# SyncE's order of loads and stores in the edge passes of a graph layer

**Profiler page.** The page is one execution under the profiler, slowest core; times in us unless marked ns, Lnnn a source line. Parts: engine busy times, 40 slices in busy tenths (PEclk is TensorE's granted clock), DMA queues, the critical chain, the costliest instruction groups (busy, mean ns, idle before and its releaser), DMA issues. The chain is left out here.

```text
span 2218.4 us, 51633 instructions
## 1 busy us (share of the span) xinstructions
PE 1938.9 (87%) x9037; PEld 1183.7 (53%) x9038; DVE 1583.0 (71%) x2653; ACT 1342.2 (61%) x4751; POOL 1182.3 (53%) x1200
## 2 busy tenths in 40 slices
PE   5889999999999999398999999999999964399896
PEld 2346555565555555143565555555565534266564
DVE  7768887888888888465888888888888866522221
ACT  1228888787888888122588888788788843121111
POOL 3245655565665656143665656565565534155554
PEclk9999999999999999599999999999999975599999
DMA  5668888888888888565888888888888848523332
GB/s 174 171 201 250 251 254 253 242 257 245 261 250 246 253 249 260 167 198 165 258 257 255 251 259 251 251 252 257 250 253 258 252 147 277 174 45 54 52 52 35
DMA packets 344504, 470.56 MB, mean 212 GB/s; under 512 B 66587, under 2 KB 279043, under 8 KB 344454
## 3 DMA queue, kind: packets, MB, share of 16 engines
q0 software_dynamic: 85632, 231.07, 38.6%
q1 hardware_dynamic: 257982, 238.12, 34.5%
q10 hardware_dynamic: 840, 0.83, 0.1%
HBM read 393.57 MB, written 94.38 MB: 220 GB/s over the span
## 5 line engine op out<-in xcount | busy, mean ns | idle before, releaser
L865 POOL DMA_INDIRECT e_work<-kv_table,e_si x880 | 899.2, 1022 | 600.7 <-PE e_ps_s L922 315.3
L895 PE MATMUL e_ps_e<-e_we,e_ft 112*128 112x256 f32 x3520 | 885.2, 395 | 70.6 <-DMA e_ft<-in_ft 46.5
L975 ACT ACTIVATE e_work<-e_work 128x64 f32<-128x64 f32 x3440 | 868.2, 335 | 11.3
L895 PEld LDWEIGHTS e_ps_e<-e_we,e_ft 112*128 112x128 f32 x3520 | 638.7, 191 | 292.9 <-issue 153.5
L1033 DVE TENSOR_TENSOR e_work<-e_work,e_ps_e 128x1024 f32<-128x1024 f32 x440 | 534.4, 1214 | 48.5 <-DMA e_work<-kv_table,e_si 44.0
L1044 DVE TENSOR_TENSOR e_prod<-e_work,e_ps_q 128x512 f32<-128x512 f32 x440 | 298.4, 678 | 96.4 <-issue 95.1
L907 PE MATMUL e_ps_q<-q,e_hotT 64*128 x880 | 306.7, 429 | 12.0 <-issue 10.1
L993 ACT COPY e_q_odd<-q 64x256 f32 x440 | 176.8, 402 | 222.1 <-issue 191.5
L910 PE MATMUL e_ps_q<-e_q_odd,e_hotT 64*128 64x256 f32 x880 | 306.9, 429 | 0.0
L1051 DVE TENSOR_REDUCE e_lg<-e_prod 128x8 f32<-128x512 f32 x440 | 299.7, 681 | 3.0
L922 PE MATMUL e_ps_s<-e_work,e_seg 128*64 128x264 f32 x1760 | 296.6, 418 | 0.9 <-issue 0.9
(11 more groups left out here) (261 smaller groups left out, 1447.4 us busy)
## 6 DMA issues: line engine op xcount, KB each, us to landing
e_ft<-in_ft SPq DMA_DIRECT2D x880, 112.0 KB
partials<-e_res SPq DMA_DIRECT2D x440, 132.0 KB
e_drow<-local_dst SPq DMA_DIRECT2D x176, 80.0 KB
e_work<-kv_table,e_si POOLq DMA_INDIRECT x880
kv_table<-first_outs SPq DMA_DIRECT2D x25, 256.0 KB
kv_table<-middle_outs SPq DMA_DIRECT2D x25, 256.0 KB
w<-in_w1x SPq DMA_DIRECT2D x8, 512.0 KB, 8.2
w<-in_w2x SPq DMA_DIRECT2D x8, 512.0 KB, 8.2
```

The costliest lines, as they stand in the source:

```text
L865: nc.gpsimd.indirect_dma_start(work[:, par, i, p, KAT:SLOT], None, tables["kv"], bass.IndirectOffsetOnAxis(si[:, par, g:g + 1], 0), bounds ...
L895: mm = nc.tensor.matmul(ps_e[:, pair_slot(par, p), i], ft[:, par, i, p, c], we[:, c], start=(c == 0), stop=(c == 1))
L975: mul = nc.scalar.activation(row[:, h * HW:h * HW + C], row[:, VAT + h * C:VAT + (h + 1) * C], ACT.Copy, scale=row[:, h * HW + C:(h + 1) * ...
```

**Old kernel.**

| | before |
|---|---|
| median of 3 launches | 2218.87 us (2218.26 to 2220.95) |
| profiled execution, its own time | 2220.15 us |
| its span in the trace | 2218.4 us |
| mean granted TensorE clock | 0.946 |
| TensorE matmul busy | 1938.9 us (87%) |
| TensorE weight load busy | 1183.7 us (53%) |
| VectorE busy | 1583.0 us (71%) |
| ScalarE busy | 1342.2 us (61%) |
| GpSimd busy | 1182.3 us (53%) |
| DMA packets | 344504, of which 66587 under 512 B |
| DMA queue q1 (SyncE's), share of 16 engines | 34.5% |
| DMA queue q0 (GpSimd's), share of 16 engines | 38.6% |

**Reference program.**

```python
q = (x @ Wq + bq).reshape(n, H, C)          # H = 4, C = 64
k = (x @ Wk + bk).reshape(n, H, C)
v = (x @ Wv + bv).reshape(n, H, C)
e = (edge_attr @ We).reshape(-1, H, C)      # edge_attr: 50000 x 194
kj = k[src] + e
vj = v[src] + e
logits = jnp.einsum('ehc,ehc->eh', q[dst], kj) / np.sqrt(C)
m = segment_max(logits, dst)
ex = jnp.exp(logits - m[dst])
denom = segment_sum(ex, dst)
a = ex / (denom[dst] + 1e-16)
agg = segment_sum(vj * a[:, :, None], dst)
return agg.reshape(n, H * C) + x @ Ws + bs
```

**Change tried.** SyncE's stage is written anew as a loop over the five pairs. For each pair p of group u it waits until TensorE is done with the features of pair p of group u, issues the features of pair p of group u + 1, and stores one pair's sums from nine pairs back. The node rows of group u + 1 go behind the first pair's features, after a wait for VectorE's one-hot matrix of group u - 1; the index columns go behind the third pair's, after a wait for the last join of group u - 1. The node rows are one DMA instead of two, written as runs of 640 elements instead of 5 times 128. The tile numbers are read without the run-time bounds check. `wait_alone` is a wait followed by an increment of a semaphore that nobody reads; VectorE's wait for the node rows counts 16 a group instead of 32. Nothing else is touched.

```diff
--- before.py
+++ after.py
@@ -190,25 +190,28 @@
     def column(self, u, i, p):
         return u * G + i * PAIRS + p
 
-    def tile_of(self, sp, u, i, p):
+    def columns(self, u):
+        return slice(u * G, (u + 1) * G) if isinstance(u, int) else ds(u * G, G)
+
+    def tile_of(self, u, i, p):
+
         col = self.column(u, i, p)
         col = slice(col, col + 1) if isinstance(u, int) else ds(col, 1)
-        return sp.value_load(self.k["slots"][0:1, 0, col], min_val=0, max_val=T - 1)
+        return self.nc.values_load_multi_w_load_instructions(
+            self.k["slots"][0:1, 0, col], engines=(mybir.EngineType.SP,), min_val=0, max_val=T - 1,
+            skip_runtime_bounds_check_because="slot_rows counts at most T begins, less one, and not below 0")[1][0]
 
     def rows_of_nodes(self, sp, u, par):
-        for i in range(2):
-            lo = self.column(u, i, 0)
-            rows = self.tables["local"][lo:lo + PAIRS] if isinstance(u, int) else self.tables["local"][ds(lo, PAIRS)]
-            sp.dma_start(self.drow[i * WIN:(i + 1) * WIN, par], rows[None].to_broadcast([WIN, PAIRS, P])
-                         ).then_inc(self.s_dr[par], 16)
+        rows = self.tables["local"][self.columns(u)].rearrange("(i q) e -> i (q e)", i=2)
+        sp.dma_start(self.drow[:, par].rearrange("p q e -> p (q e)"),
+                     rows[:, None].to_broadcast([2, WIN, PAIRS * P])).then_inc(self.s_dr[par], 16)
 
     def index(self, sp, u, par):
-        col = slice(u * G, (u + 1) * G) if isinstance(u, int) else ds(u * G, G)
-        sp.dma_start(self.si[:, par], self.k["src_col"][:, col]).then_inc(self.s_index[par], 16)
+        sp.dma_start(self.si[:, par], self.k["src_col"][:, self.columns(u)]).then_inc(self.s_index[par], 16)
 
     def features(self, sp, u, par, p):
         for i in range(2):
-            t = self.tile_of(sp, u, i, p)
+            t = self.tile_of(u, i, p)
             sp.dma_start(self.ft[:, par, i, p],
                          self.a["ft"][ds(t, 1)].rearrange("o r c e -> r (o c) e")).then_inc(self.s_ft[par][p], 16)
 
@@ -774,6 +777,7 @@
             sem(n) for n in ("e", "q", "eInSbuf", "prod", "logits", "turned", "scan", "maxT", "diff",
                              "expw", "seg", "hotT", "weighted", "sums", "res", "maxBack", "maxcol"))
         s_tpassed, s_ppassed, s_apassed, s_odd = sem("tpassed"), sem("ppassed"), sem("apassed"), sem("oddQueries")
+        s_spassed = sem("spassed")
         s_g = [[sem(f"gathered{i}_{p}") for p in range(PAIRS)] for i in range(2)]
         s_st = [sem(f"stored{i}") for i in range(2)]
         block = ctx.enter_context(nc.Block())
@@ -826,26 +830,28 @@
                 sp.dma_start(rows, res[:, par, p]).then_inc(s_st[par], 16)
 
             def stage(u, par, half2, has_a, has_c):
-                if has_c:
-
-                    sp.wait_ge(s_ee, u * PAIRS)
-                if has_a and not is_last(u):
-                    load_next(u, par)
-                if has_c and not early(u, 2):
-                    for p in range(PAIRS - 2, PAIRS):
-                        store(u - 2, par, p)
-                if has_c:
-                    for p in range(PAIRS - 2):
-                        store(u - 1, 1 - par, p)
-
-            def load_next(u, par):
-                loads.index(sp, u + 1, 1 - par)
-                loads.rows_of_nodes(sp, u + 1, 1 - par)
+
+
                 for p in range(PAIRS):
-                    loads.features(sp, u + 1, 1 - par, p)
+                    if has_a and not is_last(u):
+                        wait_alone(sp, s_e, u * PAIRS + (p + 1), s_spassed)
+                        loads.features(sp, u + 1, 1 - par, p)
+                    if p + 1 < PAIRS:
+                        if not early(u, 2):
+                            store(u - 2, par, p + 1)
+                    elif has_c:
+                        store(u - 1, 1 - par, 0)
+                    if p == 0 and has_a and not is_last(u):
+                        if has_c:
+                            wait_alone(sp, s_hotT, u, s_spassed)
+                        loads.rows_of_nodes(sp, u + 1, 1 - par)
+                    if p == 2 and has_a and not is_last(u):
+                        if has_c:
+                            wait_alone(sp, s_ee, u * PAIRS, s_spassed)
+                        loads.index(sp, u + 1, 1 - par)
 
             stages(sp, stage)
-            for p in range(PAIRS - 2, PAIRS):
+            for p in range(1, PAIRS):
                 store(HALVES - 1, 1, p)
             for i in range(2):
                 sp.wait_ge(s_st[i], 16 * PAIRS * (HALVES // 2))
@@ -1086,7 +1092,7 @@
 
             def turned_hot(u, par, use):
 
-                v.wait_ge(s_dr[par], use * 32)
+                v.wait_ge(s_dr[par], use * 16)
                 nc.vector.tensor_scalar(hotT[:, par], drow[:, par], k["own_n"][:, 0:1], None, ALU.is_equal
                                         ).then_inc(s_hotT, 1)
```

**Outcome.** The edit cost 11.2% of the run time.

The changed kernel takes 2468.11 us (median; 2459.79 to 2478.81), before it was 2219.91 us: ratio 1.112, interval 1.109 to 1.114. It is 248 us slower, where 50 us less had been forecast.

The account below looks back on a forecast made before the run. The prediction took SyncE as close to full, making TensorE and VectorE wait in the edge passes. Feature waits of 44 us plus a few us of late joins gave 50 us off 2218.9, so 2169 us, between 2140 and 2200.

Parts of the forecast that it names:

- SyncE is full: In the edge passes, SyncE is close to full, one group's stores beginning at 500.01 and the next's at 517.37 us.
- the waits that the change adds to SyncE: In SyncE's new order, seven added waits need no long stand, because what they ask for lies slots back.
- longer runs: In the node row loads, rows turn into longer runs, so the DMA engines are relieved; no time given.
- the 66,587 packets under 512 B: Count of small DMA packets in the kernel before, given beside the claim that node rows become longer runs.
- 44 us of TensorE's waits for features: In the two edge passes, TensorE's feature waits are 22.1 us a pass, so 44 us for two.
- late joins: At VectorE's joins, delayed by node row waits and holding up TensorE's next product: a few us added to the gain.
- seventeen: In SyncE's queue, the change drops one of seventeen issues; no separate time given.
- The strongest other side: In SyncE's in-order queue, one late store holds all later features: 0.2 us for each of 88 groups, 2236 us; slower 0.06.

**Why the prediction was wrong.**

The prediction was for 2169 us, 50 us faster, on the ground that SyncE is full. The kernel came out 248 us slower.

**The main cause: the index columns of the next group are issued too late.** They are 5 KB a group, but GpSimd can start no gather of the group without them. Before, they were the first thing that SyncE issued in a stage. The change puts them behind TensorE's third feature product of the group and behind that turn's features and store. In the trace after, the index load is issued at 514.22 us and the first gather follows at 521.01, with GpSimd idle 5.06 us before it. The gathered rows let VectorE join at 527.60, TensorE's feature product behind that runs until 533.15, SyncE then issues two features and a store, and the next index load leaves at 535.82. That closes a circuit which sets the pace: 21.6 us from index load to index load in this group, 20.1 us on average, against 17.0 us a group before. With the index load two turns earlier and nothing else altered the changed kernel took 2272.3 us instead of 2468.1, 196 us less. The kernel before with its index load merely moved behind six features took 2384.0 us (one launch) instead of 2220.8.

TensorE's rows bear the same mark. Right behind the first join of a group VectorE makes the running maxima `e_mT`, and TensorE waits for them ahead of one small matmul a group. TensorE was idle there 4.2 us in all before and 143.6 us after, 155.2 us in the kernel before with the index load late, and 18.0 us in the changed kernel with it early. TensorE's whole idle time rose by 137 us.

The step that failed: the forecast looked at the waits that the change adds to SyncE, said that none needs a long stand because what they ask for lies slots back, and put the later index load at nothing in its sum. SyncE stood 167.2 us for TensorE's products between 200 and 900 us, up to 8.7 us at a time. For the features such a stand is harmless, as they are issued a group ahead; the index columns stand in the same queue behind it, and they are needed at once. The question to ask of them was how long is left between their issue and their use. The page of before did not warn, because it put most of the idle time ahead of the gathers (315.3 of 600.7 us) down to `e_ps_s`. The forecast priced the waits and left out the order.

**The second cost: node rows in one DMA.** The forecast said that they would be "longer runs" and would relieve the DMA engines, with the 66,587 packets under 512 B as a sign. Both are wrong. In the DMA records the node rows are 128 packets of 1280 B a group, before and after. What changed is how many go at a time. When this alone was altered, they took 5.2 us instead of 2.2 us, with 1.6 packets under way on average instead of 4.1, and one or two in 93% of that time where there had been up to 16. That kernel took 2273.5 us instead of 2220.8. The packets that disappeared tell the same: 257982 - 255342 = 2640 on SyncE's queue, all of them writes of 4 B, which is 30 for each of 88 groups. If every engine of a DMA ends with one such write, two DMAs on 16 engines each give 32 and one DMA on two engines gives 2. By this count the merged load runs on two engines.

The Trainium skill, "DMA: Bandwidth & Descriptors", section "Why a DMA increments its semaphore by 16 and not by 1", says that a DMA issued from SyncE uses the largest number of engines, up to 16, that divides the slowest dimension over 1 of both sides, and that each engine used posts its own completion. The same page's "Rules for kernel authors" warns of a small outermost dimension for that reason. The trace agrees: the outermost dimension of the source went from 64 to 2, and with it went 30 writes a group. That the gathered rows come later is measured (VectorE's waits for them rose from 44.0 to 178.4 us with the node rows alone in one DMA); why they and the features do not pass the node rows on the other engines is not shown. In the new order this cost was larger: with the index load early, putting the node rows back into two DMAs took the kernel from 2272.3 to 2153.7 us, 119 us.

**What was right: there was slack worth about what was forecast.** The terms were 44 us of TensorE's waits for features and a few us of late joins, 50 us of TensorE's idle time in all. With both costs taken out, and pairwise features, late stores and unchecked reads kept, the kernel took 2153.7 us, ratio 0.970 (0.968 to 0.973): 67 us less. In the profiled executions TensorE's idle time fell by 54 us, close to the forecast, and its busy time by 13 us, which the forecast did not have. In two stretches of 690 us together TensorE's idle time fell from 27.4 to 8.8 us. Which of the three parts kept brings the gain was not separated. Ten features took 8.40 instead of 10.84 us of SyncE's time when their reads lost the bounds check, about a quarter of a microsecond a read. So the change is a gain of 67 us and two losses that together are 315 us (196 + 119), which is the 248 us measured within the rounding. This split is for taking the index first, and the other order was not run. A slip without effect: SyncE issues 18 DMAs a group before, not seventeen.

**The strongest other side** was named as a store that holds later features back, for 2236 us. In the trace after, SyncE does not stand for ScalarE between 200 and 900 us; it stands for TensorE, 167.2 us, and that is the circuit through the index columns seen from SyncE. With both costs taken out the same wait is 18.3 us.

**The clock adds to it, by how much is open.** Where TensorE was busy 1.65 of 5 us, the next 5 us had a granted clock of 0.66, so part of them ran at 1.2 GHz, and a group of eight feature matmuls took 3.06 instead of 1.99 us. The profiled span grew by 240 us: TensorE's idle time by 137 us and its busy time, for the same matmuls, by 102 us. The product lies inside the circuit, so the longer product lengthens it; but the low clock came with the idle time and went with it: in the kernel with both costs taken out the busy time is 1926.2 us, against 1938.9 us before. The Trainium skill, "TensorE: Matmul & The Clock Gate", section "Part 1: The HAM clock gate", has the clock at 1.2 GHz after idle time. The trace agrees: the granted clock was 1.00 until the stretch with 1.65 of 5 us busy and 0.66 behind it.

Open is why unchecked reads and node rows in one DMA together cost 80 us in the old order when the node rows alone cost 53; reads alone were not run.

**What to carry to other kernels.**

When a queue of loads is reordered, list for each load the first instruction that needs it and the time between; the smallest load may be the one that opens the next group. If its issue waits for an engine that in turn waits for what the load opens, walk the circuit and add it up: if the sum is more than the present period, the kernel cannot turn faster than that sum. Before two DMAs are merged to save an issue, look at the outermost dimension that is left: here two large rows put on two engines what 64 rows had spread over many.

**What the runs showed of the hardware.**

- The place of a single small load in a queue can cost much: 5 KB of indices behind six features instead of ahead of them cost 163 us in 88 groups, 1.9 us a group (one launch).
- 160 KB of node rows as 2 x 64 rows of 1280 B in one DMA took 5.2 us where 64 rows twice took 2.2 us, with the same 128 packets. With the reads unchecked too they took 5.5 us, and for most of 1.8 us of that only one to two tenths of the DMA engines were busy at 40 to 50 GB/s, though two feature loads had been issued.
- The writes of 4 B on SyncE's queue counted the engines here: 30 fewer for each load that went from twice 16 engines to 2.
